# The scan of batch 0 in two halves of the tokens, with the second half partly inside the matrix products

## What was changed

Every stage of batch 0 up to the features of the second norm is done for tokens 0 to 511 and for tokens 512 to 1023 apart. The second half scan starts from the last column of the first (`last`). The decays of one tile come from one matmul (both parts stacked on 64 rows) instead of two. GpSimd normalizes 16 tiles: four of batch 0, the eight of batch 1, and four for the second norm; it also scales four half tiles of features. The second norm's statistics come from `bn_stats` on VectorE instead of squares on ScalarE. ScalarE takes the copies of the first features, which VectorE made. Five half scans of the second half stand ahead of the first product, three inside its first two steps; the second half's norm, normalized tiles, transposes and row sums stand in the first four steps (`second_half`). Cut to what matters, in the order GpSimd, TensorE, ScalarE, VectorE:

```diff
...
+            def normalized(dst, src, q, i, signal):
+                nc.gpsimd.tensor_scalar(dst, src, st[:, q, RS, i:i + 1], st[:, q, NB, i:i + 1], ALU.mult,
+                                        ALU.add).then_inc(signal, 1)
+            pool.wait_ge(rs_rdy, 2)
+            for i in range(4, T):
+                pool.wait_ge(z_tp[0], i - 1)
+                normalized(zt[:, i % 2, :], xs[0][:, i, :], NORM1, i, z0_rdy)
+            pool.wait_ge(rs_rdy, 3)
+            for i in range(T):
+                nc.gpsimd.tensor_scalar(zt1[:, i, :], xs[1][:, i, :], st[:, NORM1 + 1, RS, i:i + 1],
+                                        st[:, NORM1 + 1, NB, i:i + 1], ALU.mult, ALU.add).then_inc(z_rdy[1], 1)
+            pool.wait_ge(rs_rdy, 4)
+            pool.wait_ge(z_tp[0], T)
+            for i in range(4):
+                if i >= 2:
+                    pool.wait_ge(z_tp[2], i - 1)
+                normalized(zt[:, i % 2, :], xs[0][:, i, :], NORM2, i, z_rdy[2])
+            pool.wait_ge(z_ev[2], 4)
+            for t in range(4, T):
+                x = reg[RF][:, t, 0:HALF]
+                nc.gpsimd.tensor_scalar(x, x, col("g_ffn", t), col("b_ffn", t), ALU.mult, ALU.add).then_inc(fn11_rdy, 1)
...
+                h, j = divmod(i, 4)
+                pe.wait_ge(z_ev[b], i + 1)
+                if b and i == 0:
+                    pe.wait_ge(dt_v, 1)
+                    pe.wait_ge(dt_abs, 1)
+                if b and i == 4:
+                    pe.wait_ge(z_ev[2], 7)
+                dst = tp[0] if b and h else ps[1]
                 for t in range(T):
-                    last = nc.tensor.matmul(ps[0][0:R, i * P:(i + 1) * P], wgain[:, t, :],
-                                            xn[b][:, t, i * P:(i + 1) * P], start=t == 0, stop=t == T - 1)
...
+                    last_mm = nc.tensor.matmul(dst[64 * h:64 * h + 64, h * HALF + j * P:h * HALF + (j + 1) * P],
+                                               wgain[:, t, :],
+                                               xn[b][:, t, i * P:(i + 1) * P], start=t == 0, stop=t == T - 1)
+                if j == 3:
+                    last_mm.then_inc(dt_mm, 1)
...
+            def decay_tile(h, t):
+                if h == 0 and t == 0:
+                    pe.wait_ge(bsel_rdy, 1)
+                    pe.wait_ge(dtb_rdy, 1)
+                    pe.wait_ge(dec_rdy, 1)
+                if h == 1 and t == 0:
+                    pe.wait_ge(dec_rdy, 2)
+                    pe.wait_ge(z_ev[1], T)
                 if t >= 2:
-                    pe.wait_ge(scan_done, t - 1)
+                    pe.wait_ge(scan_done, T * h + t - 1)
+                rows = slice(2 * h * R, 2 * (h + 1) * R)
+                nc.tensor.matmul((tp if h else ps)[0][:, t % 2 * HALF:(t % 2 + 1) * HALF], bsel[rows, t * P:(t + 1) * P],
+                                 dec_q[rows], start=True, stop=True).then_inc(dec_bc, 1)
+            def states(h, t):
+                pe.wait_ge(scan_done, T * h + t + 1)
+                if h == 0 and t == 0:
+                    pe.wait_ge(z_ev[0], T)
+                if T * h + t >= 2:
+                    pe.wait_ge(u_done, T * h + t - 1)
+                for j in range(4):
+                    c0 = h * HALF + j * P
+                    last_t = nc.tensor.transpose(tp[1][:, t % 2 * HALF + j * P:t % 2 * HALF + (j + 1) * P],
+                                                 xn[0][:, t, c0:c0 + P], ident[:])
+                last_t.then_inc(s_tp, 1)
...
+                if i == 6:
+                    decay_tile(0, 0)
+                    decay_tile(0, 1)
                 if i >= 1 and i + 1 < T:
                     token_tile(0, i + 1)
                 row_sums(0, i)
-            for t in range(T):
-                decay_tile(t)
-                token_tile(1, t)
-            states()
-            for i in range(T):
-                row_sums(1, i)
-            for i in range(T):
-                token_tile(2, i)
+                if i == 6:
+                    decay_tile(0, 2)
+            states(0, 0)
+            decay_tile(0, 3)
+            states(0, 1)
+            decay_tile(0, 4)
+            token_tile(1, 0)
+            for t in range(5, T):
+                decay_tile(0, t)
+                states(0, t - 3)
+                token_tile(1, t - 4)
+                row_sums(1, t - 5)
+            for t in range(5, T):
+                states(0, t)
+                token_tile(1, t - 1)
+            token_tile(1, 7)
+            row_sums(1, 3)
+            decay_tile(1, 0)
+            decay_tile(1, 1)
+            token_tile(2, 0)
+            decay_tile(1, 2)
+            states(1, 0)
+            token_tile(2, 1)
+            decay_tile(1, 3)
+            states(1, 1)
+            token_tile(2, 2)
+            decay_tile(1, 4)
+            states(1, 2)
+            token_tile(2, 3)
+            def second_half(gs, k):
+                if (gs, k) == (0, 1):
+                    decay_tile(1, 5)
+                    states(1, 3)
+                if (gs, k) == (0, 3):
+                    decay_tile(1, 6)
+                    states(1, 4)
+                if (gs, k) == (1, 1):
+                    decay_tile(1, 7)
+                    states(1, 5)
+                if (gs, k) == (1, 3):
+                    states(1, 6)
+                if (gs, k) == (2, 1):
+                    states(1, 7)
+                if (gs, k) == (3, 3):
+                    for i in range(4, T):
+                        token_tile(2, i)
+                    for i in range(4, T):
+                        row_sums(1, i)
...
+                if gs == 2:
+                    evict(1)
+                    second_half()
...
+                nc.vector.tensor_tensor_scan(x, (tp if h else ps)[0][:, t % 2 * HALF:(t % 2 + 1) * HALF], x,
+                                             last[:, t:t + 1] if h else 0.0, ALU.mult, ALU.add).then_inc(scan_done, 1)
+            def output(h, t):
+                x = xs[0][:, 4 * h:4 * h + 4, t * P:(t + 1) * P]
+                dve.wait_ge(s_tp, T * h + t + 1)
+                nc.vector.tensor_tensor(x, tp[1][:, t % 2 * HALF:(t % 2 + 1) * HALF].rearrange("p (i f) -> p i f", i=4), x,
+                                        ALU.add).then_inc(u_done, 1)
...
+            def moments_2(h, c):
+                dve.wait_ge(u_done, T * h + 4 * c + 4)
+                for i in range(4 * h, 4 * h + 4):
+                    ins = nc.vector.bn_stats(bst[:, i, 2 * c:2 * c + 2, :], xs[0][:, i, c * HALF:(c + 1) * HALF])
+                if c:
+                    link(ins)
+            def z_tile(i):
+                dve.wait_ge(z_tp[2], i - 1)
+                nc.vector.tensor_scalar(late_zt(i), xs[0][:, i, :].rearrange("p (e c) -> p e c", e=2),
+                                        st[:, NORM2, RS, i:i + 1], st[:, NORM2, NB, i:i + 1], ALU.mult,
+                                        ALU.add).then_inc(z_rdy[2], 1)
+            def fn_half(t, h):
+                x = reg[RF][:, t, h * HALF:(h + 1) * HALF]
+                nc.vector.tensor_scalar(x, x, col("g_ffn", t), col("b_ffn", t), ALU.mult, ALU.add).then_inc(fn_rdy, 1)
...
+            lo, hi = slice(0, 4), slice(4, T)
+            for i in range(T):
+                dve.wait_ge(x_in[0][i], 16)
+                ins = moments(xs[0][:, i, :], i)
+                if i == 3:
+                    link(ins)
+                    norm_begin(NORM1, lo)
+                    norm_end(NORM1, 0, lo)
+            link(ins)
...
+            for i in range(1, 5):
+                moments_1(i)
             dt_sum(0)
-            dve.wait_ge(ea_rdy, 1)
-            nc.vector.tensor_scalar(acol[:, 2:3], acol[:, 1:2], -1.0, None, ALU.mult).then_inc(nega_rdy, 1)
-            gain()
+            for t in range(4):
+                gain(t)
+            moments_1(5)
             dt_max(0)
+            for t in range(4, T):
+                gain(t)
+            moments_1(6)
             dec_low(0)
-            layer_norm(NORM1 + 1)
-            scan()
-            output()
-            layer_norm_2()
-            features(2)
+            scan(0, 0)
+            scan(0, 1)
+            moments_1(7)
+            scan(0, 2)
+            norm_begin(NORM1 + 1, slice(0, T), bst_1)
+            output(0, 0)
+            scan(0, 3)
+            output(0, 1)
+            norm_end(NORM1 + 1, 2)
+            scan(0, 4)
+            output(0, 2)
             dt_sum(1)
-
+            scan(0, 5)
+            output(0, 3)
+            scan(0, 6)
+            output(0, 4)
+            dt_max(1)
+            scan(0, 7)
+            output(0, 5)
+            dve.wait_ge(scan_done, T)
+            nc.vector.tensor_copy(last[:], xn[0][:, :, HALF - 1]).then_inc(last_rdy, 1)
+            moments_2(0, 0)
+            output(0, 6)
+            dec_low(1)
+            output(0, 7)
+            moments_2(0, 1)
+            norm_begin(NORM2, lo)
+            norm_end(NORM2, 3, lo)
+            dt_sum(2)
+            scan(1, 0)
+            scan(1, 1)
```

(208 more changed lines are left out.)

332 lines of the change are left out of this document (129 added, 203 removed).

## The program it belongs to

```python
xn = _ln(x, g_ssm, b_ssm)                                   # norm of each token over its 1024 features
dt = jax.nn.softplus(jnp.einsum('bsrc,c->bsr', xn, w_dt) + b_dt)
log_a = dt * A_cont
cs = jnp.cumsum(log_a, axis=1)
log_M = cs[:, :, None, :] - cs[:, None, :, :]
M = jnp.where(tmask[None, :, :, None], jnp.exp(log_M), 0.0)
ssm_out = jnp.einsum('btjr,bjrc->btrc', M, xn) + x          # a scan: state = exp(log_a) * state + xn
fn = _ln(ssm_out, g_ffn, b_ffn).reshape(b, s, d * d)
h = jax.nn.gelu(fn @ W1 + bb1, approximate=False)
y = (h @ W2 + bb2).reshape(b, s, d, d)
...
```

## Baseline

| what | value |
| --- | --- |
| median of 3 runs | 2323.91 us (2323.75 to 2326.35) |
| the profiled execution's own time | 2321.9 us |
| its span in the profile | 2320.1 us |
| TensorE busy in the span | 2250.4 us (97%) |
| VectorE busy | 1824.5 us (79%) |
| ScalarE busy | 1176.0 us (51%) |
| GpSimd busy | 134.0 us (6%) |
| mean granted TensorE clock | 0.987 of full speed |

### Profiler output for the unedited kernel

How to read it: one execution, slowest core, us unless ns; L and a number is a source line. 1 busy time by engine, 2 the same in 40 slices (tenths; PEclk the granted TensorE clock), 3 DMA queues, 4 the chain that set the end, 5 groups by cost and what they waited for, 6 DMA issues and landing times.

```text
span 2320.1 us, 25784 instructions
## 1 busy us (share of the span) xinstructions
PE 2250.4 (97%) x10120; PEld 1854.2 (80%) x10120; DVE 1824.5 (79%) x1784; ACT 1176.0 (51%) x1266; POOL 134.0 (6%) x119
## 2 busy tenths in 40 slices
PE   4979999999999999999999999999999999999999
PEld 3767777778888888888888887888888888888887
DVE  7587888888688888876887789876876788767766
ACT  3565345445465463553544554436754553377442
POOL 1000000000000000000000000000010000000100
PEclk9699999999999999999999999999999999999999
DMA  3436536535646674244352755255357643553652
GB/s 155 163 78 161 140 87 163 139 82 128 172 128 176 222 171 104 62 109 109 91 109 55 200 138 171 37 139 124 64 135 210 188 121 53 129 129 54 153 146 82
DMA packets 149399, 294.55 MB, mean 127 GB/s; under 512 B 6048, under 2 KB 30624, under 8 KB 149280
## 3 DMA queue, kind: packets, MB, share of 16 engines
q0 software_dynamic: 52272, 106.96, 26.5%
q1 hardware_dynamic: 96864, 185.88, 22.7%
q10 hardware_dynamic: 144, 0.06, 0.0%
HBM read 212.92 MB, written 29.36 MB: 104 GB/s over the span
## 4 chain that ended last, share of the span: by engine, by line
PE 86%; DVE 10%; issue 2%; ACT 2%; DMA 0%; DVEq 0%; SPq 0%; ACTq 0%
PE ps L833 82%; PE tp L707 2%; DVE ring_lo L1286 2%; PE ps L725 1%; DVE pb_lo L1286 1%; PE ps L734 1%; DVE pb_raw L1375 1%; DVE pb_raw L1376 1%; DVE pb_raw L1370 1%; DVE vs L1327 1%; DVE reg_w L1314 1%; DVE pb_raw L1374 0%; DVE pb_raw L1369 0%; DVE reg_h L1432 0%; ACT pb_hi L973 0%
## 5 line engine op out<-in xcount | busy, mean ns | idle before, releaser
L833 PE MATMUL ps<-pb_hi,ring_hi 128*128 128x512 f32 x3136 | 970.9, 391 | 25.9 <-DVE pb_lo L1286 20.0
L833 PE MATMUL ps<-pb_lo,ring_hi 128*128 128x512 f32 x3136 | 966.6, 389 | 0.0
L833 PE MATMUL ps<-pb_hi,ring_lo 128*128 128x512 f32 x3136 | 966.3, 389 | 0.0
L833 PEld LDWEIGHTS ps<-pb_hi,ring_hi 128*128 128x128 f32 x3136 | 585.1, 188 | 155.1 <-issue 33.8
L833 PEld LDWEIGHTS ps<-pb_hi,ring_lo 128*128 128x128 f32 x3136 | 589.0, 188 | 123.3
L833 PEld LDWEIGHTS ps<-pb_lo,ring_hi 128*128 128x128 f32 x3136 | 589.1, 188 | 122.9
L951 ACT ACTIVATE ring_hi<-reg_w 128x1024 fp32r<-128x1024 f32 x192 | 203.9, 1062 | 367.6 <-PE ps L833 313.6
L1286 DVE TENSOR_TENSOR ring_lo<-reg_w,ring_hi 128x1024 fp32r<-128x1024 f32 x192 | 234.2, 1220 | 82.8 <-ACT ring_hi L951 82.6
L951 ACT ACTIVATE ring_hi<-reg_h 128x1024 fp32r<-128x1024 f32 x108 | 115.2, 1066 | 288.4 <-PE ps L833 222.0
L1432 DVE TENSOR_TENSOR reg_c<-reg_c,ps 128x1024 f32<-128x1024 f32 x124 | 150.9, 1217 | 119.9 <-PE ps L833 119.9
L973 ACT ACTIVATE pb_hi<-pb_raw 128x1024 fp32r<-128x1024 f32 x116 | 123.1, 1061 | 162.0 <-DVE pb_raw L1376 61.3
(11 more groups left out here) (197 smaller groups left out, 1624.7 us busy)
## 6 DMA issues: line engine op xcount, KB each, us to landing
reg_w<-in_L_conv_W SPq DMA_DIRECT2D x64, 1024.0 KB, 5.2
reg_w<-in_L_conv_W POOLq DMA_DIRECT2D x32, 1024.0 KB, 8.4
reg_h<-reg_h POOLq DMA_DIRECT2D x16, 1024.0 KB, 8.0
reg_f<-reg_f POOLq DMA_DIRECT2D x13, 1024.0 KB, 9.2
reg_f<-x_scratch SPq DMA_DIRECT2D x24, 512.0 KB, 7.2
reg_w<-reg_w POOLq DMA_DIRECT2D x10, 1024.0 KB, 8.0
reg_c<-reg_c POOLq DMA_DIRECT2D x9, 1024.0 KB, 8.0
x_scratch<-reg_c SPq DMA_DIRECT2D x16, 512.0 KB, 6.7
```

What stands on the lines that cost most here:

```text
L833: last = nc.tensor.matmul(ps[h][:, e * HALF:(e + 1) * HALF], w[:, e * P:(e + 1) * P], m, start=p in (P1, P5, P2) and k == 0 and i == 0, st ...
```

## Timing with the edit

The kernel needs nearly the same time, 0.33% less.

The changed kernel takes 2315.3 us (median of 6 runs, 2314.61 to 2320.47) against 2323.51 us before (6 runs, 2321.8 to 2326.35): 0.9967 of before, 95% interval 0.9955 to 0.9979, 8.2 us less. The profiled execution took 2314.68 us with a span of 2313.0 us, 7.1 us under the span before.

The account below looks back on a forecast made before the run. The one-engine-at-a-time chain before the first product was the bound: products 37 us earlier, mostly paid back on full VectorE; fifth step near 147 instead of 163, 3 us more given back, 2324 - 13 = 2311 us, 8 in 10 between 2296 and 2326.

Parts of the forecast that it names:

- The first half scan near 41 us: Batch 0's prologue: with four row sums before the softplus, the first half scan can start near 41 instead of 62.5 us.
- the first half's norm near 85: Batch 0's prologue: the norm of the first four tiles ends near 85 us, where the norm before ended at 110.8.
- the products near 102: End of the prologue: after four transposes, copies and half scalings the products start near 102 us, 37 us earlier.
- A GpSimd tile near 1.5 us: Chain up to the products: a tile on GpSimd, which no row prices, takes about 1.5 us.
- The feared 4 us: Slower case, chain to the products: GpSimd tile 4 us; with half-clock transposes some 20 us, 2331 us; slower overall 0.19.
- the half clock: Slower case, before the products: interleaved transposes at half clock; with slow GpSimd tiles some 20 us; slower overall 0.19.
- VectorE is full beside the first steps: First four product steps: VectorE is already busy 5.97 of 6 us, so added work stretches the steps.
- its extra 20 us: First four product steps: about 20 us of second-half scans, outputs, statistics, norm, tiles and scalings added on VectorE.
- 147 was forecast: Fifth product step, which needs the second half's features: put near 147 us instead of 163.
- the 17 us that were forecast for TensorE's part: First four product steps: about 17 us of transposes and row sums added on TensorE, stretching the steps.
- Then 3 us more are given back, because VectorE has no lead: After the fifth step: 3 us more of the gain are lost because VectorE then has no lead.
- The sum, 2311 us: Whole kernel: 2324 - 13 = 2311 us, 8 times in 10 between 2296 and 2326; 0.68 faster by over 0.2%.

## Looking back

### Why the prediction was right, and where it was wrong

The main cause, outright: the gain of 8.2 us is the shorter chain through batch 0's prologue, and not the early start of the products. With the whole second half put ahead of the products, and the rest as changed, the first product starts 8.2 us earlier than before (131.4 against 139.63, with 4.79 us taken off by which its first half scan came later than the changed kernel's), and the kernel takes 0.9964 of before where the change takes 0.9967. The change starts the products at 104.93, but of these 34.7 us 13.65 are left at the fifth step, 9.1 at the seventh, 7.1 at the end. And the shorter chain needs GpSimd: with its 16 tiles put back on ScalarE the kernel took 2321.63 us, 0.9992 of before, 4.4 us above the changed kernel by the lowest runs and 6.3 by the medians, so 4 to 6 us of the gain hang on them.

Point by point:

- **The first half scan near 41 us, the first half's norm near 85, the products near 102.** Measured 42.59, 85.99 and 104.93. The mechanism was right: four row sums instead of eight ahead of the softplus, shorter passes, no full stop between stages. The last 2 us come partly from VectorE's four half scalings, 3.22 us beside GpSimd's, where the same four later took 1.97 us alone.
- **A GpSimd tile near 1.5 us.** 1.20 us, each of the 16. The feared 4 us did not come, and the half clock came only in part of the interleaved stretch: the granted clock was 0.71 from 42.6 to 60 us, 1.00 from 60 to 70 and 0.81 to 0.84 from 70 to 100, where it had been 0.50 before from 70 to 80. From 100.5 to 110.8, into the first step, it was 0.50.
- **VectorE is full beside the first steps, so its extra 20 us stretch them.** It had room. The 5.97 us busy of 6 from which this was read are the end of the first four steps alone; over all four VectorE was busy for 18.71 of 23.4 us before, and for 22.42 of 28.6 in the changed kernel. They grew by only 5.2 us. What came on top was TensorE's 11.8 us of transposes and row sums and a wait of 4.1 us, behind the second half's features, which pass through TensorE, ScalarE and VectorE one after the other. So the fifth step came at 149.38 where 147 was forecast; the sum was nearly right, its make-up was not, so that this closeness is partly luck. The 5.2 and 11.8 us add up to the 17 us that were forecast for TensorE's part; VectorE's part was the wait, and not stretched steps. When VectorE's addition of the third step's result was moved out of that chain, the fifth step began 1.6 us earlier, the seventh 0.4, and the end came 1.5 earlier.
- **Then 3 us more are given back, because VectorE has no lead.** This is the step that failed, in size and partly in cause: 6.6 us were given back (13.65 to 7.1). Ahead of the seventh step TensorE stood 3.2 us, because ScalarE's softplus of batch 1, 4.6 us with two table loads, stood in front of the eviction that frees the PSUM buffer. Moved two steps later, it let the seventh step follow the sixth at once, and the kernel took 2312.63 us, 2.7 us less. Each of the two waits also let the clock fall: 0.79 over the fifth and sixth step, 0.52 in the 6.1 us behind the second wait. The seventh step took 8.3 us instead of 5.6 before, which cost 2.7 us of the lead. With TensorE kept at work through both waits the clock stayed up, and the kernel took 2313.99 us, 1.3 us less, though the added transposes held the seventh step 1.1 us longer. VectorE, which the forecast named, took a part too: with the softplus moved the eighth step began 5.5 us earlier, and VectorE's order behind it left 3.1 of these at the end.
- **The sum, 2311 us.** Measured 2315.3, 8.2 us less than before where 13 were forecast. By the spans it is 7.1: of the miss, 2.4 us lie at the fifth step and 3.6 behind it.

What stays open: what the halves bring without both GpSimd's tiles and the overlap, which was not run, and so how the remaining 2 to 4 us split. The smaller parts of the change (the decays from one matmul, the second norm's statistics from `bn_stats`, the first copies on ScalarE) were not undone one by one, so their shares in the shorter chain are not shown.

### What to carry to other kernels

A start that moves forward is worth what is left of it at the first step that needs the last piece of the work that was split off: write down the lead step by step until both kernels run in the same rhythm, and run the kernel once with the split-off part back in front before paying for an overlap. When work moves in time, the small passes that were placed in another engine's slack move with it; look at what each of them now stands in front of, above all passes that load tables ahead of an eviction. An idle engine that takes over whole tiles in a chain can be worth more than the reordering around it, as here 4 to 6 of 8 us.

### What the runs showed of the hardware

GpSimd's normalization of a 128x1024 f32 tile took 1.197 to 1.202 us sixteen times, about ScalarE's 1.24 us. Beside VectorE's scalings its half tiles were not cheap: GpSimd's four took 4.84 us together, as much as four whole ones, and VectorE's four beside them 0.80 us each in the mean instead of 0.49 later without GpSimd. The Trainium skill (SBUF — State Buffer, section "SBUF: two separate sides") says that VectorE, in some of its modes, and GpSimd take turns at a shared pair of ports, each holding it for a whole instruction while the other is blocked; the trace agrees for VectorE, which slowed from 0.49 to 0.80 us. For GpSimd no run here has the half tiles without VectorE beside them.

A table load cost ScalarE 1.28 us and no more: behind the loads at 160.36 and 162.31 the next pass began 1.29 us after the load did. The Trainium skill (ScalarE: Activation LUTs, section "What ACT_TABLE_LOAD costs") gives about 1.28 us for the load, which the trace shows, and about 1.38 us for a drain beside it, which it does not show here; the measurement decides.

TensorE does not reach its upper clock at the same moment in every execution. The row sums of the first two tiles in the kernel in which VectorE adds the third product step's result earlier:

```profile
22.68 3.67 PE L780 MATMUL ps<-reg_f,xnat 128*64 128x128 f32 x16
...
27.71 1.96 PE L780 MATMUL ps<-reg_f,xnat 128*64 128x128 f32 x16
```

The row sums of the first tile in the changed kernel:

```profile
20.77 1.96 PE L780 MATMUL ps<-reg_f,xnat 128*64 128x128 f32 x16
```

Both programs are the same up to there, and TensorE's first transposes start at 15.90 and 15.89 us. The granted clock, as recorded in the trace, begins with the upper level at 27.1 us in the first kernel and at 18.6 us in the second, in the first between its slow row sums and its fast ones, in the second ahead of all of them. Ahead of that first record a window prints 1.00, which measures nothing. The three profiled executions with such a slow first row sum have their first half scan at 46.92 to 47.38 us. What makes the clock rise earlier or later was not found.
